# A fused perceiver block: two quantisation steps fewer, and another order of the last self-attention

**Profiler page.** The page is one execution under the profiler, slowest core; times in us unless marked ns, Lnnn a source line. Parts: engine busy times, 40 slices in busy tenths (PEclk is TensorE's granted clock), DMA queues, the critical chain, the costliest instruction groups (busy, mean ns, idle before and its releaser), DMA issues.

```text
span 359.2 us, 7652 instructions
## 1 busy us (share of the span) xinstructions
PE 348.7 (97%) x2713; PEld 279.3 (78%) x2713; DVE 234.8 (65%) x436; ACT 251.8 (70%) x1162; POOL 50.9 (14%) x60
## 2 busy tenths in 40 slices
PE   7999999999999999999999999998999999979896
PEld 7888888888888888888886888687788888636455
DVE  2894668766877687678652854374655755557884
ACT  3465498877887788788875787576889898934300
POOL 7002020111111111111111120111111111200000
PEclk9999999999999999999999999999999999999999
DMA  7995703563446446643636655282533344810001
GB/s 278 387 212 118 266 0 97 111 205 98 103 107 203 104 99 187 176 143 90 204 90 199 198 139 163 71 297 66 176 100 95 97 105 118 312 71 1 2 0 58
DMA packets 27926, 49.79 MB, mean 139 GB/s; under 512 B 4712, under 2 KB 8048, under 8 KB 26864
## 3 DMA queue, kind: packets, MB, share of 16 engines
q1 hardware_dynamic: 27872, 49.30, 47.2%
q10 hardware_dynamic: 16, 0.00, 0.0%
HBM read 23.60 MB, written 0.52 MB: 67 GB/s over the span
## 4 chain that ended last, share of the span: by engine, by line
PE 84%; DVE 8%; ACT 5%; issue 1%; POOL 0%; POOLq 0%; DVEq 0%; ACTq 0%
PE score L802 12%; PE proj L733 8%; PE proj L731 8%; PE proj L732 8%; PE att L809 8%; PE proj L721 7%; PE proj L722 7%; PE proj L723 7%; ACT ex L648 4%; PE proj L712 3%; PE score L776 2%; DVE kS L1143 2%; PE score L746 2%; PE proj L967 1%; PE score L984 1%
## 5 line engine op out<-in xcount | busy, mean ns | idle before, releaser
L648 ACT ACTIVATE ex<-score,negmax 128x128 f32<-128x128 f32 x512 | 180.8, 381 | 41.9 <-DVE negmax L1343 41.1
L1343 DVE TENSOR_REDUCE negmax<-score 128x4 f32<-128x512 f32 x128 | 87.2, 685 | 60.5 <-PE score L802 60.0
L648 ACT ACTIVATION_READ_ACCUMULATOR ex<-score,negmax 128x1 f32 x512 | 112.7, 220 | 0.0
L456 POOL TENSOR_TENSOR vn<-v,rsums 128x512 f32<-128x512 f32 x31 | 35.7, 1152 | 237.5 <-DVE rsums L1354 237.5
L731 PE MATMUL proj<-wkv_hi,ctxT_hi 128*128 128x512 f32 (+1 forms) x144 | 53.4, 371 | 0.0
L733 PE MATMUL proj<-wkv_hi,ctxT_lo 128*128 128x512 f32 (+1 forms) x144 | 53.2, 369 | 0.0
L732 PE MATMUL proj<-wkv_lo,ctxT_hi 128*128 128x512 f32 (+1 forms) x144 | 53.1, 369 | 0.0
L721 PE MATMUL proj<-ctxT_hi,wkv_hi 128*128 128x512 f32 x120 | 47.5, 396 | 1.0 <-DVE ctxT_lo L1130 1.0
L722 PE MATMUL proj<-ctxT_lo,wkv_hi 128*128 128x512 f32 x120 | 47.5, 396 | 0.0
L723 PE MATMUL proj<-ctxT_hi,wkv_lo 128*128 128x512 f32 x120 | 47.4, 395 | 0.0
L802 PE MATMUL score<-q1S,kS 128*128 128x256 f32 x192 | 36.1, 306 | 0.0
(11 more groups left out here) (260 smaller groups left out, 435.1 us busy)
## 6 DMA issues: line engine op xcount, KB each, us to landing
raw<-in_ctx SPq DMA_DIRECT2D x8, 1024.0 KB, 5.1
kS<-k_hi SPq DMA_DIRECT2D x120, 64.0 KB, 2.0
kS<-k_hi SPq DMA_DIRECT2D x60, 128.0 KB, 2.4
kS<-k_lo SPq DMA_DIRECT2D x58, 128.0 KB, 2.3
ex<-in_L_xattn_Wkv SPq DMA_DIRECT2D x2, 512.0 KB, 6.9
v<-in_L_xattn_Wq SPq DMA_DIRECT2D x1, 1024.0 KB, 9.7
ex<-in_L_xattn_Wkv SPq DMA_DIRECT2D x1, 1024.0 KB, 10.0
fw<-in_L_ffn_weight SPq DMA_DIRECT2D x1, 1024.0 KB, 7.7
```

Of the source, the lines that this page charges most:

```text
L456: nc.gpsimd.tensor_tensor(vn[:, q % 2].rearrange("p t (j d) -> p t j d", j=HG), v[:, u % 2, :, m * P:(m + 1) * P].rearrange("p t (j d) -> ...
L648: ins = nc.scalar.activation(ex[:, q % 2, t, j], score[t][:, j * TQ:(j + 1) * TQ], ACT.Exp, bias=negmax[:, t, j:j + 1], accum_out=sums[:, ...
L1343: nc.vector.tensor_reduce(negmax[:, t], score[t][:].rearrange("p (j q) -> p j q", j=HG), AX.X, ALU.max, negate=True).then_inc(maxed, 1)
```

**Starting point.**

- median of 3 runs: 361.28 us (361.24 to 361.78)
- profiled execution: 361.0 us
- its span: 359.2 us
- TensorE busy, 327.8 to 342 us: 13.22 of 14.20 us
- VectorE busy, 327.8 to 342 us: 11.28 of 14.20 us
- VectorE busy, 342 to 352 us: 9.38 of 10.00 us
- TensorE busy (fillers included), 342 to 352 us: 9.26 of 10.00 us
- TensorE waits on VectorE, 20 to 316 us: 1.3 us in all
- chain: end of the query transposes to the global heads (TensorE, 335.38 to 335.79): 0.41 us
- chain: quantisation of batch 1: 341.97 to 351.94 us
- granted clock of TensorE: 1.00 throughout

**Computes.**

```python
x = x + xattn(layernorm(x), ctx)     # 16 heads over 2048 context rows, softmax over the queries
x = x + attn(layernorm(x))           # 4 local heads (causal softmax), 12 global heads (linear, blocks of 64)
x = x + ffn(layernorm(x))            # its input and weight quantised to FP6 (e2m3) in blocks of 32, then x @ w.T + bias

# self-attention: q, k, v = x @ Wq, x @ Wk, x @ Wv
# local:  softmax(where(causal, q k^T / sqrt(32), -max)) v
# global: softmax(q) (k'^T v / sum k'), k' = elu(k) + 1, first 64 rows are 0
# quantisation: scale = max(max|block| / 7.5, 1e-30); q = nearest value of the grid to block / scale,
#               and the lower of the two where they are equally near; result q * scale
```

**Modification.** The quantisation has 11 steps instead of 13. Before: one rounding, then a test for ties and a correction. After: two roundings at neighbouring offsets and their minimum. The causal mask and the identity are copied to fp32r tiles by ScalarE, so that the mask product is one pass; the masking value is now a power of two. GpSimd adds the output bias to batch 1's rows in place of a TensorE product. The values, the local values, the key-value products and the rows come in another order, and the local heads stand between the groups of the output projection.

```diff
-NEG = -3.0e38
+NEG = -2.0 ** 126
-ROUND = 1.5 * 2.0 ** 20
+ROUND = 1.25 * 2.0 ** 20
+NEXT = 1.0 + 2.0 ** -23
-QUANT_STEPS = 13
+QUANT_STEPS = 11
...
         # GpSimd
             ffn_power(0)
+            pool.wait_ge(done["rows_kept"], 1)
+            add_bias(1, 1)
             ffn_power(1)
...
         # ScalarE
+            act.wait_ge(consts, 8)
+            nc.scalar.activation(mask_ops[:, 0], ident[:], ACT.Copy).then_inc(done["mask_ops"], 1)
+            nc.scalar.activation(mask_ops[:, 1], causal[:], ACT.Copy).then_inc(done["mask_ops"], 1)
             norm_T_out(1)
...
         # TensorE
             def dots_mask():
-                pe.wait_ge(consts, 8)
-                nc.tensor.matmul(dots_bank[1][:].rearrange("p (j k) -> p j k", j=LH), ident[:],
-                                 causal[:].unsqueeze(1).to_broadcast([P, LH, P]), start=True, stop=False)
+                pe.wait_ge(done["mask_ops"], 2)
+                nc.tensor.matmul(dots_bank[1][:].rearrange("p (j k) -> p j k", j=LH), mask_ops[:, 0],
+                                 mask_ops[:, 1].unsqueeze(1).to_broadcast([P, LH, P]), start=True, stop=False)
...
             def self_rows():
-                pe.wait_ge(done["rows_kept"], 1)
+                pe.wait_ge(done["bias_added"], B + 2)
                 pe.wait_ge(done["gv_out"], B)
-                pe.wait_ge(abo_loaded, 16)
                 nc.tensor.matmul(self_bank[1][:], ident[:], xt[:, 1], start=True, stop=False)
-                nc.tensor.matmul(self_bank[1][:], ident[:], bias_rows[:, 1], start=False, stop=False)
...
             global_qk(1, range(C))
+            global_v(1)
             dots_mask()
             dots(1)
-            global_v(1)
+            kv(1)
             local_v(1)
-            kv(1)
+            gq_T(1)
             self_rows()
-            gq_T(1)
             global_heads(1)
             dots_T(1)
-            self_proj(1, range(1, C))
+            self_proj(1, range(1, 2))
             local_heads(1)
+            self_proj(1, range(2, C))
             self_proj(1, range(0, 1))
...
         # VectorE, quantise
-                    5: lambda: V.tensor_scalar(p2, p2, 1.0, None, ALU.max),
-                    6: lambda: V.scalar_tensor_tensor(t, p2, ROUND, y, ALU.mult, ALU.add),
-                    7: lambda: V.scalar_tensor_tensor(t, p2, ROUND, t, ALU.mult, ALU.subtract),
-                    8: lambda: V.scalar_tensor_tensor(y, t, -1.0, y, ALU.mult, ALU.subtract),
-                    9: lambda: V.scalar_tensor_tensor(y, y, 16.0, p2, ALU.mult, ALU.is_ge),
-                    10: lambda: V.tensor_tensor(y, y, p2, ALU.mult),
-                    11: lambda: V.scalar_tensor_tensor(t, y, 0.125, t, ALU.mult, ALU.add),
-                    12: lambda: V.scalar_tensor_tensor(by_block(src), by_block(t), -1.0, wide(scale),
+                    5: lambda: V.tensor_scalar(p2, p2, 1.0, ROUND, ALU.max, ALU.mult),
+                    6: lambda: V.tensor_tensor(t, p2, y, ALU.add),
+                    7: lambda: V.scalar_tensor_tensor(y, p2, NEXT, y, ALU.mult, ALU.add),
+                    8: lambda: V.scalar_tensor_tensor(t, t, NEXT, y, ALU.mult, ALU.min),
+                    9: lambda: V.scalar_tensor_tensor(t, p2, NEXT, t, ALU.mult, ALU.subtract),
+                    10: lambda: V.scalar_tensor_tensor(by_block(src), by_block(t), -1.0, wide(scale),
                                                        ALU.mult, ALU.mult),
```

More of the change, by code:

```diff
@@ L122 @@
     "lqk_done", "lqk_out", "gqk_done", "gq_shifted", "gq_exp", "gk_exp", "gq_soft", "gk_ready", "lv_done", "lv_out", "gv_done", "gv_out",
-    "attn_zero", "dots", "dots_masked", "dots_exp", "dots_soft", "gq_T", "gq_T_out", "dots_T", "dots_T_out",
+    "attn_zero", "mask_ops", "dots", "dots_masked", "dots_exp", "dots_soft", "gq_T", "gq_T_out", "dots_T", "dots_T_out",
     "kv_done", "kv_ready", "loc_done", "loc_out", "glob_done", "glob_out", "self_proj", "w_quant", "quantised", "quant_T", "quant_T_out",
@@ L190, in perceiver_block @@
         lk_blocks = sb("lk_blocks", [P, LH, TQ])
-        spare = sb("spare", [P, E])
+        mask_ops = sb("mask_ops", [P, 2, P], F32R)
+        spare = sb("spare", [P, E - 2 * P])
         qS = (q0S, q1S)
```

**After the run.** Change in run time: -0.74%.

| | before | after |
|---|---|---|
| median, 4 runs each | 361.48 us (361.24 to 361.78) | 358.80 us (358.52 to 359.13) |
| ratio, 95% interval | | 0.9926 (0.9909 to 0.9943) |
| span of the profiled execution | 359.2 us | 356.8 us |
| last reciprocal of the main loop to the end of the span ("the tail") | 359.2 - 316.86 = 42.34 us | 356.8 - 317.14 = 39.66 us |
| global queries and keys done to the end of the output projection | 327.81 to 341.95, 14.14 us | 328.09 to 339.73, 11.64 us |

In the traces the main loop has no part in it: the last reciprocal comes at 316.86 us before and at 317.14 after. It is 2.68 us shorter.

The account below looks back on a forecast made before the run. In the last 40 us TensorE and VectorE take turns setting the end: 2.2 us from TensorE's self-attention queue plus 0.4 from batch 1's shorter quantisation make 2.6 us, so 358.7 us. Range 357.7 to 359.6 us.

Parts of the forecast that it names:

- TensorE's queue sets the time of the self-attention: Batch 1's self-attention, 327.8 to 342 us: TensorE almost never idle; 2.2 us leave its queue, quantisation begins near 339.7, not 341.97.
- 0.7 us for the mask: Mask product in batch 1's self-attention: 1.06 us in two instructions becomes one fp32r product of about 0.24; some 0.7 us go.
- 0.86 for the bias: Bias product on TensorE in batch 1's self-attention: 0.86 us goes altogether, as GpSimd adds the row while otherwise idle.
- the two waits that the order removes: TensorE in batch 1's self-attention: 0.45 us idle around the local heads' copy and 0.41 for the transposed queries go.
- gave 0.2 back: Batch 1's self-attention: the new order puts VectorE's softmax and kv rows closer to TensorE, costing 0.2 us.
- The order's term: Reordered TensorE queue in batch 1's self-attention: saves waits of 0.45 and 0.41 us, less 0.2 given back.
- The danger it named: Reordered tail: each new handover waits 0.7 us and more for VectorE or ScalarE, ending near 361.5 us; same 0.03.
- Only a part of batch 1's shorter chain counts: Batch 1's quantisation: VectorE 1.45 us shorter, but TensorE with twenty fillers arrives last; about 0.4 us gained, one lost.
- The shorter quantisation of batch 0 costs nothing: Batch 0's quantisation on VectorE ends at about the same time as the output projection, so it costs nothing.
- The main loop gave nothing that can be seen, as forecast: Weight quantisation in the main loop: TensorE hardly waits there, so its shortening gains nothing.

**Why the prediction was right, and where it was not.**

**The main cause of the 2.7 us** (361.48 to 358.80 us) is that batch 1's self-attention, from its queries and keys to its output projection, takes 11.64 us where it took 14.14, because TensorE's queue there is shorter and waits less. The tail, from the last reciprocal of the main loop to the end of the span, is 2.68 us shorter. Three parts carry this. With the mask product alone put back to plain fp32 the tail was 0.65 us longer than in the new kernel (the kernel took 359.41 us), with the bias product alone back on TensorE 0.81 us (359.53 us), with TensorE's old order alone 0.94 us (360.09 us). The two quantisation steps fewer for batch 1 add 0.2 us, and the two fewer for batch 0 are what lets the whole gain of the self-attention through.

**TensorE's queue sets the time of the self-attention: held in the main.** The prediction took 0.7 us for the mask, 0.86 for the bias, 0.45 and 0.41 for the two waits that the order removes (for ScalarE's copy of the local heads and for the transposed queries), and gave 0.2 back, 2.2 us in all. Measured from the last reciprocal, batch 1's normalisation and quantisation begin 2.48 us earlier: 22.63 us behind it and not 25.11. The bias was sized right: 0.81 us of tail. So was the mask, 0.65 us, but not by its working. The prediction set 0.24 us for one rounded pass against the 1.06 us of the old product, which makes 0.82 and not its "some 0.7". In the chain the rounded product is 0.43 us. The 0.24 is the distance of such products when they follow each other (0.23 us in the main loop), and 1.06 us is the plain product where nothing like it stands ahead; right behind another of 512 columns a plain one takes 0.86, and 0.86 less 0.23 is 0.63. The order's term, 0.66 us net, was too low: 0.94, 0.85 of it the two waits, the rest the balance of smaller gaps. The 0.2 given back is there, 0.22 us of idle TensorE beside VectorE's softmax. What the prediction did not have is that the chain there leaves TensorE for 2.1 us (330.71 to 332.83 us of the new trace), since the products beside it take nearly as long. The danger it named, a wait of 0.7 us and more at each new handover, did not come: ahead of the query transposes TensorE waits 0.22 us, ahead of the global heads and the transposes of the local softmax not at all.

**Only a part of batch 1's shorter chain counts: held, and the part is smaller still.** The prediction gave 0.4 us for 1.45 us fewer on VectorE, since the twenty filler products in TensorE's queue, ahead of the transposes of batch 1's quantised rows, were not made fewer. With the shorter quantisation alone the tail was 0.22 us shorter and the median, 361.41 against 361.58 us, was not distinguishable from no change; VectorE's chain was 1.46 us shorter all the same (from its first step behind the output projection to its last, 9.97 us with 13 steps and 8.5 with 11). The 0.4 was read from the weight load's wait of 0.45 us, and that is the term that was mis-sized. The fillers started at 347.45 us in the old kernel. In the new one, where nothing else holds them up, the transposes start 4.32 us behind the first filler (345.25 and 349.57 us), so the old queue could have issued them at about 351.77; they started at 351.99, a slack of 0.22 us. In the new kernel the rows are ready 1.29 us before TensorE turns to them; with fourteen filler products instead of twenty the kernel took 357.41 us and the tail gave back 1.15 us.

**"The shorter quantisation of batch 0 costs nothing": true as far as it went, and it hid a dependence.** The prediction saw that batch 0's steps end at about the time of the output projection (339.23 and 339.73 us in the new trace) and drew no gain from them. They are worth 0.93 us, but only together with the shorter self-attention. The three changes to the self-attention with the old quantisation of 13 steps took 360.67 us and shortened the tail by 1.53 us where they shorten it by 2.46 with 11, because VectorE's nine remaining steps for batch 0 then ended at 341.64 us of that trace, 0.95 us after the output projection (340.69): the wait had moved from TensorE's queue to VectorE's. Two of those steps are 1.4 us, which turns 0.95 us too late into 0.5 us in time. The total was right without this step, since the sum was made for both parts at once.

**The total: 2.6 us forecast, 2.7 measured** (358.7 and 358.80 us). That it is this close is in part luck, as two misses offset each other: 0.3 us too little for the self-attention, 0.2 too much for the shorter quantisation of batch 1. The main loop gave nothing that can be seen, as forecast: the weight quantisation's eight steps fewer leave TensorE as busy as it was (149.68 of 150 us from 20 to 170 us, before and after). In the old kernel TensorE waits there for VectorE 1.8 us from 20 to 316 us (1.0, 0.5 and 0.3), not the 1.3 us given beside the profile before; that is small too.

**What to carry to other kernels.**

Where two engines meet, shortening the later one is worth at most the distance to the other, until the other is shortened too. Here VectorE was 0.83 us ahead of TensorE at the output projection and came there 0.71 us earlier itself, which capped the three changes to the self-attention at 1.53 us of their 2.46, and TensorE was 0.22 us ahead of VectorE at the last transposes, which left 0.22 us of 1.46. So price both queues up to each meeting point, and expect the value of a change to depend on its neighbours. Filler work that keeps an engine's clock up is a fixed length in its queue; whenever the chain that it covers gets shorter, it has to be cut by about as much, or it becomes the path; here twenty products, 4.3 us, were too many and fourteen about right. To read how much room is left there, take the time at which the queue could have issued the next product, not the idle time that the weight load shows.

**What the runs showed of the hardware.**

**Beside GpSimd's addition a small step of VectorE takes longer.** Timeline of the kernel after:

```profile
324.65 0.69 DVE L1109 TENSOR_REDUCE small<-xn 128x16 f32<-128x512 f32 x1
...
324.98 1.27 POOL L450 TENSOR_TENSOR xt<-xt,bias_rows 128x512 f32<-128x512 f32 x1
...
325.37 0.91 DVE L1326 TENSOR_SCALAR small<-small,rstd_scaled 128x16 f32<-128x16 f32 x1
```

and of the kernel with the bias on TensorE, where GpSimd has no addition:

```profile
324.87 0.24 DVE L1326 TENSOR_SCALAR small<-small,rstd_scaled 128x16 f32<-128x16 f32 x1
```

The same step on 16 columns takes 0.24 us alone and 0.91 beside the addition, and it ends at 326.28 us, 0.03 us after the addition does (326.25). In the four other kernels with the addition it takes 0.91 us too, and ends 0.03 to 0.04 us after it. The reduction in front of it, begun before the addition, keeps its 0.69 us. That the step stood until GpSimd was done is what its end suggests; since the addition begins at the same distance ahead of it each time, the runs do not exclude that it only ran slower. The Trainium skill, page "SBUF — State Buffer", section "SBUF: two separate sides", says of the pair of ports that the two engines share that it is "an exclusive lock, not a bandwidth split": whoever starts first has it for the whole instruction. The rows of this case fit that for the step, without proving it; whether the step ran in one of the two-port modes, which is one of the cases the page names for VectorE, is not visible in it. Here it costs nothing, as VectorE still has 0.78 us of idle time, 1.45 in the old kernel, before its next wait ends at 328.14 us. The prediction had counted the addition as free because GpSimd was idle; it is free only because VectorE had idle time there too.

**The same product has two prices in the chain, 0.2 us apart.** In the chain of the kernel with the bias on TensorE two plain products of 512 columns, of the same shape and type, stand one behind the other:

```profile
332.76 1.05 PE proj L963 x2
333.82 0.86 PE proj L964 x2
```

Rounded to fp32r, products of 512 columns follow each other every 0.23 us. Timeline of the new kernel's main loop, and the weight load of its mask product:

```profile
298.12 0.40 PE L730 MATMUL proj<-ctxT_lo,wkv_hi 128*128 128x512 f32 x1
298.35 0.40 PE L731 MATMUL proj<-ctxT_hi,wkv_lo 128*128 128x512 f32 x1
...
329.32 0.19 PEld L910 LDWEIGHTS proj<-mask_ops 128*128 128x128 f32 x1 [0.28 <-issue]
```

The rounded mask product, a single one, is 0.43 us in the chain, again 0.2 more than 0.23; plain it is 1.05 to 1.06. So a saving comes out right only when both prices are taken in the same place: 1.06 less 0.43, or 0.86 less 0.23, each 0.63 us, and 0.65 us of tail was measured. Where the 0.2 us come from is not shown. The weight load of the mask product starts together with it, at 329.32 us, and its 0.19 us would fit.
